# A graph layer on one core: gathers into sixteen early buffers, a rearranged end, and one gathered tile of 72 fetched row by row by ScalarE

## What was changed

- Groups 13 to 16 are gathered into the sixteen tile buffers in which early groups 6 to 9 lay, and wait for those groups instead of groups 10 to 13; groups 17 to 19 then take the ring slots that groups 11, 12 and 10 leave, so that from there on every group waits for the group three positions earlier among those in the ring.
- Tile 1 of group 3 of every third period from period 5 to 32 (ten tiles in all) isn't gathered by GpSimd. ScalarE loads its 128 indices, reads them into registers and issues one DMA of 1 KB for each row, three or eight rows a group (at most 43 a period), right after its copy of the group; two buffers alternate. The padding tile, number 831, isn't gathered at all.
- The loop bodies are now six periods long; the order of `part` beside the last groups, of the last `finish`, of the work on early groups and of the residual additions changes, and the output goes in 15 pieces that begin with one, one and two chunks. SyncE loads the edge weights in place of ScalarE, after five pieces of `x`.

```diff
+        def spare(g, t):
+            return early_b[:, (g - spare_first) * TILES + t, :]
+        def hand_use(i, r):
+            return (1 if r == 0 else 0), i + 1
+        def hand_next(i, r):
+            return (0, i + 1) if r < HAND_EVERY else (1, i + 2)
+        def has_hand(k, q, r):
+            return q == HAND_Q and r % HAND_EVERY == 0 and not (isinstance(k, int) and (k < HAND_FIRST or k >= hand_end))
...
# POOL
+            def free_after(g):
+                if known(g, EARLY, EARLY + 1):
+                    return g - EARLY + 2 + RING
+                if known(g, EARLY + 2):
+                    return 1 + RING
+                if in_spare(g):
+                    return g - spare_first + 2 * RING + 1 + RING
+                if known(g, spare_end, spare_end + 1):
+                    return g - spare_end + EARLY + 2 + RING
+                if known(g, spare_end + 2):
+                    return EARLY + 3 + RING
+                return g + 1
...
+                pool.wait_ge(passed, free_after(g))
                 carry_waits(pool)
                 for t in range(TILES):
+                    if has_hand(k, q, r) and t == HAND_T or isinstance(g, int) and g * TILES + t >= tiles:
+                        continue
+                    to = spare(g, t) if in_spare(g) else ring[:, q % RING * TILES + t, :]
                     pool.indirect_dma_start(
-                        out=ring[:, q % RING * TILES + t, 0:D], out_offset=None, in_=h_dram,
+                        out=to[:, 0:D], out_offset=None, in_=h_dram,
...
# PE
+                by_hand = has_hand(k, q, r)
+                if by_hand:
+                    buf, use = hand_use(i, r)
+                    pe.wait_ge(hand_gathered[buf], 16 * P * use)
...
-            edge_loop(pe, group, product_and_last)
+            edge_loop(pe, group, product_and_last, ((0, 1), (2,), (3, 4), (5,)))
...
# ACT
+            def hand_load_idx(k, u):
+                first = (k * (GROUPS * TILES) + (HAND_Q * TILES + HAND_T)) * P
+                act.dma_start(hand_idx[0:1, u, :], src[bass.ds(first, P)].rearrange("(a e) -> a e", a=1)
+                              ).then_inc(hand_idx_loaded[u], 16)
+            def hand_rows(k, q, i, r):
...
+                    regs = hand_regs[0:end - first]
+                    act.reg_load(regs, hand_idx[0:1, buf, first:end])
+                    for n, reg in enumerate(regs):
+                        row = act.snap(reg, min_val=0, max_val=N - 1)
+                        act.dma_start(hand[buf][first + n:first + n + 1, 0:D], h_dram[bass.ds(row, 1), :]
+                                      ).then_inc(hand_gathered[buf], 16)
...
+                act.activation(grp[:, :], group_ps[q % 2], ACT.Copy).then_inc(grp_kept, 1)
+                if not known(k, periods):
+                    hand_rows(k, q, i, r)
...
# DVE
                 if known(k, periods) and q == rest - 1:
+                    part(4, periods - 1, 1)
                     for m in (q - 1, q):
                         add(k * GROUPS + m, m, b)
...
-            edge_loop(dve, group, part)
+            edge_loop(dve, group, part, ((0,), (1,), (2, 3), ()))
```

More of the change, by code:

```diff
@@ L30 @@
 EARLY = 10
+SPARE = 4
+HAND_Q, HAND_T = 3, 1
+HAND_ROWS = (0, 8, 11, 19, 27, 35, 43)
+HAND_FIRST = 5
+HAND_EVERY = 3
+ADD_CYCLES = 3
+HAND_PARTS = (0, 43, 86, P)
 LEAD = 6
-ADDING = 24
 EARLY_BESIDE = {5: 0, 7: 1, 8: 2, 9: 3, 10: 4, 11: 5}
@@ L141, in build @@
         assert early_tiles == RING * TILES + 12 + 16
+        hand = [thr[:, 0:D + 1].bitcast(F32), flat[:, 16 * (D + 1):17 * (D + 1)]]
+        hand_idx = sb("hand_idx", [1, 2, P], I32)
         e_mv = sb("e_mv", [P, early_tiles, 2])
@@ L152, in early, with in_spare @@
             return early_b[:, t - RING * TILES - 12, :]
+        spare_first = EARLY + RING
+        spare_end = spare_first + SPARE
+        spare_in_slot = [sum(1 for g in range(spare_first, spare_end) if g % RING == k) for k in range(RING)]
+        def in_spare(g):
+            return isinstance(g, int) and spare_first <= g < spare_end
+        def spare(g, t):
+            return early_b[:, (g - spare_first) * TILES + t, :]
+        assert SPARE * TILES == 16 and spare_end <= 3 * GROUPS
         first_in_slot = [g for k in range(RING) for g in range(EARLY, EARLY + RING) if g % RING == k]
@@ L216, in build @@
         gathered = sems("gathered", RING)
+        spare_gathered = sems("spare_gathered", SPARE)
+        hand_ones = sem("hand_ones")
+        hand_idx_loaded = sems("hand_idx_loaded", 2)
+        hand_gathered = sems("hand_gathered", 2)
         sel_steps = sem("sel_steps")
@@ L234, in build @@
         blk_steps = sem("blk_steps")
+        last_inv = sem("last_inv")
         val_ready = sem("val_ready")
@@ L250, in super_of, with piece_rows, piece_view @@
             return (SUPER, P) if s < supers else (1, tail_rows)
+        pieces = [(0, 1), (1, 1), (2, 2)] + [(c, SUPER) for c in range(SUPER, full, SUPER)] + [(full, 1)]
+        def piece_rows(c, n):
+            return tail_rows if c == full else P
+        def piece_view(t, c, n, by_rows):
+            some = t[c * P:c * P + (n - 1) * P + piece_rows(c, n), :]
+            return some.rearrange("(p c) n -> p c n", c=n) if by_rows else some.rearrange("(c p) n -> p c n", c=n)
         def super_rows(t, s):
             n, rows = super_of(s)
-            return t[s * SUPER * P:s * SUPER * P + (n - 1) * P + rows, :].rearrange("(p c) n -> p c n", c=n)
+            return piece_view(t, s * SUPER, n, s > 0)
         def super_chunks(s):
@@ L267, in block_of @@
             return j * NB - margin, 0, NB
-        def edge_loop(engine, group, part):
-            def period(k, b, n, adds_residual=False):
-                for q in range(n):
-                    group(k, b, q, adds_residual)
-                    if not known(k, 0):
-                        part(q, k - 1, 1 - b)
[L277 to L289, removed]
+        CYCLE = 2 * HAND_EVERY
@@ new lines, in build, with from_pool @@
+        cycles = (periods - HAND_FIRST) // CYCLE
+        edge_tiles = -(-E // P)
+        hand_end = HAND_FIRST + cycles * CYCLE + HAND_EVERY + 1
+        assert HAND_Q % RING == 0 and CYCLE % 2 == 0 and hand_end <= periods and HAND_FIRST % 2
+        def hand_use(i, r):
+            return (1 if r == 0 else 0), i + 1
+        def hand_next(i, r):
+            return (0, i + 1) if r < HAND_EVERY else (1, i + 2)
+        def from_pool(i, r, q):
+            groups_in_period = q // RING + 1 - first_in_slot[q % RING] // RING
+            if not (isinstance(i, int) and (HAND_FIRST + CYCLE * i + r) * GROUPS + q < spare_end):
+                groups_in_period -= spare_in_slot[q % RING]
+            tiles = (2 * TILES * CYCLE) * i + TILES * (2 * (HAND_FIRST + r) + groups_in_period)
+            if known(HAND_FIRST + CYCLE * i + r, periods) and q == rest - 1:
+                tiles = tiles - (slots - edge_tiles)
+            if q % RING == HAND_Q % RING:
+                done = sum(1 for at in (0, HAND_EVERY) if r > at or (r == at and q >= HAND_Q))
+                if isinstance(i, int):
+                    tiles = tiles - max(0, 2 * i + done)
+                else:
+                    tiles = (2 * TILES * CYCLE - 2) * i + (TILES * (2 * (HAND_FIRST + r) + groups_in_period) - done)
+            return 16 * tiles
@@ new lines, in has_hand, with edge_loop, period, static_period @@
+        def has_hand(k, q, r):
+            return q == HAND_Q and r % HAND_EVERY == 0 and not (isinstance(k, int) and (k < HAND_FIRST or k >= hand_end))
+        assert rest == 4
+        def edge_loop(engine, group, part, last_slots=((0, 1), (), (), (2, 3, 4, 5))):
+            def period(i, r, n=GROUPS, adds_residual=False):
+                k = CYCLE * i + (HAND_FIRST + r)
+                b = (HAND_FIRST + r) % 2
+                for q in range(n):
+                    group(k, b, q, i, r, adds_residual)
+                    if known(k, periods):
+                        for p in last_slots[q]:
+                            part(p, k - 1, 1 - b)
+                    elif not known(k, 0):
+                        part(q, k - 1, 1 - b)
+            def static_period(k, n=GROUPS):
+                i, r = divmod(k - HAND_FIRST, CYCLE)
+                period(i, r, n, 2 <= k < HAND_FIRST)
+            for k in range(HAND_FIRST):
+                static_period(k)
+            with engine.Fori(0, ADD_CYCLES) as i:
+                for r in range(CYCLE):
+                    period(i, r, adds_residual=True)
+            with engine.Fori(ADD_CYCLES, cycles) as i:
+                for r in range(CYCLE):
+                    period(i, r)
+            for k in range(HAND_FIRST + cycles * CYCLE, periods):
+                static_period(k)
+            static_period(periods, rest)
@@ L313, in load_edges_rest, with load_weights @@
                              a[(full_rb * P + rest_rows) * P:E].rearrange("(t e) -> t e", t=1)).then_inc(loaded, 16)
+            def load_weights():
```

(163 more changed lines are left out.)

## What the kernel has to compute

```python
h = relu(layernorm(x))
e = concat([h[src], h[dst]]) @ W1 + b1
mean_agg = seg(e) / max(deg, 1)
s = seg(abs(w)) + 1e-8;  wn = w / s[dst]          # w = edge_attr_2[:, 0]
dir_av = seg(e * abs(wn));  dir_dx = abs(seg(e * wn) - h)
out = (concat([h, mean_agg, dir_av, dir_dx]) @ W2 + b2) * node_vec1
out = relu(batchnorm(out) * gamma + beta)
result = x + h + out                               # seg: sum over the edges of a destination
```

## Where the time went without the edit

| | before |
|---|---|
| median of 3 runs | 1140.27 us (1139.39 to 1144.11) |
| the profiled execution, its time | 1144.11 us |
| the profiled execution, its span | 1142.3 us |
| POOL busy | 806.3 us (71%) |
| PE busy | 813.1 us (71%) |
| DVE busy | 654.1 us (57%) |
| ACT busy | 263.9 us (23%) |
| share of the chain that ended last | POOL 38%, issue 26%, PE 14%, DMA 9% |

### Profiler output for the unedited kernel

One profiled execution on the slowest core, in us unless ns is written; L12 is line 12 of the kernel. 1 busy time (PEld: TensorE's weight loads), 2 busy tenths in 40 slices (PEclk: granted clock), 3 DMA queues, 4 the chain that ended last, 5 costly groups with the idle time before them and its releaser, 6 DMA issues.

```text
span 1142.3 us, 18071 instructions
## 1 busy us (share of the span) xinstructions
PE 813.1 (71%) x4997; PEld 634.6 (56%) x4997; DVE 654.1 (57%) x1785; ACT 263.9 (23%) x530; POOL 806.3 (71%) x853
## 2 busy tenths in 40 slices
PE   2058778867777778777777777767877877677775
PEld 1036566656555566565565655555655656456565
DVE  6956555555555555555555555555555555555556
ACT  5862111111111111111111101111111111111106
POOL 5764777777777777777777777777777777777700
PEclk9999898898988988899899889999888888999997
DMA  9965445444455555545544444445554554444405
GB/s 330 312 193 155 131 140 143 140 144 134 141 144 143 142 144 141 143 141 145 141 122 135 141 139 137 141 141 144 144 143 144 142 144 143 142 143 130 127 10 225
DMA packets 103306, 170.89 MB, mean 150 GB/s; under 512 B 16779, under 2 KB 72045, under 8 KB 103277
## 3 DMA queue, kind: packets, MB, share of 16 engines
q0 software_dynamic: 39936, 109.11, 33.4%
q1 hardware_dynamic: 61403, 60.58, 17.4%
q10 hardware_dynamic: 1938, 0.85, 0.3%
HBM read 156.84 MB, written 13.64 MB: 149 GB/s over the span
## 4 chain that ended last, share of the span: by engine, by line
POOL 38%; issue 26%; PE 14%; DMA 9%; DVE 5%; ACT 4%; DVEq 1%; SPq 1%; POOLq 0%; ACTq 0%
POOL ring L462 38%; DMA ring<-h_rows,idx 8%; PE bank L540 6%; PE bank L558 3%; PE bank L565 2%; PE bank L551 1%; ACT y_t L759 1%; ACT y_t L672 1%; PE bank L552 1%; DVEq L1034 1%; DMA xh<-in_x 1%; DVE spread_b L971 1%; ACT ring L693 1%; DVE acc L956 0%; DVE early_stats L815 0%
## 5 line engine op out<-in xcount | busy, mean ns | idle before, releaser
L462 POOL DMA_INDIRECT ring<-h_rows,idx x792 | 762.0, 962 | 257.6 <-issue 231.6
L540 PE MATMUL bank<-ring,sel 128*64 128x257 f32 x1608 | 241.4, 423 | 271.7 <-DMA ring<-h_rows,idx 232.2
L956 DVE TENSOR_TENSOR acc<-acc,bank 128x189 f32 x416 | 146.1, 351 | 319.6 <-PE bank L552 195.4
L540 PEld LDWEIGHTS bank<-ring,sel 128*64 128x64 f32 x1608 | 112.0, 144 | 348.7 <-issue 159.4
L725 ACT ACTIVATE grp<-bank 128x257 f32<-128x257 f32 x208 | 80.5, 387 | 777.0 <-PE bank L552 777.0
L565 PE MATMUL bank<-acc,w 128*128 128x182 f32 (+2 forms) x840 | 158.8, 336 | 1.4 <-ACT acc L748 1.4
L558 PE MATMUL bank<-acc,w 128*128 128x182 f32 (+2 forms) x840 | 156.6, 342 | 0.0
L558 PEld LDWEIGHTS bank<-acc,w 128*128 128x128 f32 x840 | 146.9, 214 | 0.0
L565 PEld LDWEIGHTS bank<-acc,w 128*128 128x128 f32 x840 | 141.0, 207 | 1.9 <-ACT acc L748 1.9
L551 PE MATMUL bank<-ident,grp 128*128 128x128 f32 x416 | 102.2, 332 | 9.4 <-DVE acc L956 9.1
L971 DVE TENSOR_TENSOR spread_b<-spread_b,bank 128x364 f32<-128x364 f32 (+2 forms) x105 | 55.3, 526 | 87.6 <-PE bank L558 80.2
(11 more groups left out here) (98 smaller groups left out, 547.4 us busy)
## 6 DMA issues: line engine op xcount, KB each, us to landing
acc<-first_sums SPq DMA_DIRECT2D x34, 819.0 KB, 5.7
ring<-h_rows,idx POOLq DMA_INDIRECT x792
xh<-in_x SPq DMA_DIRECT2D x12, 512.0 KB, 12.0
h_rows<-y_t SPq DMA_DIRECT2D x12, 512.0 KB
out<-xh SPq DMA_DIRECT2D x12, 512.0 KB
h_rows_sb<-h_rows SPq DMA_DIRECT2D x33, 182.0 KB
sn<-in_node_vec SPq DMA_DIRECT2D x33, 91.0 KB, 3.4
w<-in_L_gnn_W SPq DMA_DIRECT2D x1, 1024.0 KB, 7.9
```

The source lines that it names most:

```text
L462: pool.indirect_dma_start(out=ring[:, q % RING * TILES + t, 0:D], out_offset=None, in_=h_dram, in_offset=bass.IndirectOffsetOnAxis(ap=idx[ ...
L540: last = pe.matmul(group_ps[q % 2][u * COLS:(u + 1) * COLS, :], sel[:, q % 2, t, :], early(g * TILES + t) if was_early else ring[:, q % RI ...
L956: dve.tensor_tensor(to, to, turned[:, :, u, 0:SEL].rearrange("p h (v n) -> p v h n", v=SUMS), ALU.add).then_inc(added, 1)
```

## Timing with the edit

The edit cost 9.5% of the run time.

The changed kernel took 1249.31 us (median of 4 runs, 1247.83 to 1250.8) against 1140.58 us (4 runs): a ratio of 1.095, 95% interval 1.092 to 1.098. It is 109 us slower; 1108 us were forecast.

The account below looks back on a forecast made before the run. The prediction took GpSimd's issue of gathers to bound the long middle. Savings of 13.8 us (eleven gathers), 12 us (the wait) and 6 us (the end) made 32 us: 1140.3 - 32 = 1108 us, range 1098 to 1123.

Parts of the forecast that it names:

- That GpSimd bounds the middle, 1.25 us a gather: Long middle: GpSimd's gathers bound it at 1.25 us each; eleven gathers leaving GpSimd were to save 13.8 us.
- the price of a row on ScalarE's queue: ScalarE's row fetches: about 0.35 us a row expected, against 0.52 us a row that ScalarE could pay.
- The way to the other side: ScalarE's row fetches: at 0.8 us a row, 340 us more, time near 1450 us; chance of slower 0.06.
- With the copy ahead of the rows: ScalarE in each group: the copy goes before the row fetches, which were expected to fit; no separate size given.
- GpSimd's wait of 12.58 us for a ring slot near 98 us: Group 13's wait for TensorE to sum group 10 should go, thanks to spare buffers; counted as 12 us.
- the dense work at the end: Work of the block before the last, 11.4 us: doing much before the last rows land should save 6 us.

## Review

### Why the prediction was wrong

The change made the kernel 109 us slower, and the main cause is that ScalarE's queue became the bottleneck of the middle. A row fetched by ScalarE occupies it for 0.64 us, 0.24 us to load the row's index into a register and 0.40 us to issue its DMA, where the prediction's own sum of ScalarE's idle time gave it 0.52 us a row (777.0 us before 208 copies, 7.2 rows a copy). A period that GpSimd's 24 gathers had set at 30.1 us took 34.2 us. With the row fetches alone taken out the kernel took 1128.6 us, 121 us less than the change; with all row DMAs kept but the registers loaded once before the loop, 1115.7 us; with half of the rows a period, 1116.6 us. At 0.40 us a row with 43 rows a period, or at 0.64 us with 22, the work fits; at 0.64 us with 43 rows it does not.

- **That GpSimd bounds the middle, 1.25 us a gather:** right. Taking ten gathers from it, where ScalarE has room, gave 12.9 us for 12.5 (1115.7 us with the registers loaded once, 1128.6 us with no rows fetched by ScalarE).
- **The step that failed:** the price of a row on ScalarE's queue, "I expect about 0.35 us, which fits." It was guessed between two DMA instructions of the profile, 0.23 and 0.56 us, as if a row were one instruction. A row is a register's share of a load from on-chip memory, register arithmetic, a move and the DMA. The issue measured 0.40 us, near the guess; the load of the index was not in the sum, and it measured 0.24 us. Its like stood in the trace of before, in the two lines under this list.
- **The way to the other side named the right mechanism:** a row that costs 0.8 us, more than ScalarE has, and a time near 1450 us. With the measured price its own formula gives (0.64 - 0.52) x 43 x 28 = 144 us above 1108, 1252 us; 1249 us were measured. That this is so near is partly luck: the kernel whose queue fits took 1115.7 us and not 1108, the loss above it was 134 us and not 144, and the same rows at the same price cost 53 us less when they were issued behind ScalarE's dense work, so the room isn't a fixed 0.52 us. The chance of 0.06 for it was too small for a margin of 0.17 us on a price that no row showed.
- **"With the copy ahead of the rows"** protects the copy of its own group, but not what stands behind the rows, ScalarE's dense work and its next copy. TensorE waited 133.4 us for ScalarE's absolute value, against 1.4 us before. With the rows put behind the dense part the kernel took 1196.5 us, 53 us less: the row issues then run while ScalarE's long activation (1.8 us) is still in progress, which they could not in the order of the change. How much of the 53 us comes of that was not separated.
- **GpSimd's wait of 12.58 us for a ring slot near 98 us, and the dense work at the end, 18 us together:** both terms happened in the trace (12.3 us, and 5.7 us from the last sums to the end), but the kernel without row fetches, which has both and one gather less, gained only 12.4 us by medians. Its steps from gather to gather were 4.0 us longer in all, for a cause that stays open; the rest is within the spread of the runs (1127 to 1134 us, before 1138 to 1144 us).

Register loads in the trace of before (duration min/median/max in ns):

```profile
L1034 DVEq TENSOR_LOAD <-bases x70: 526/1113/2824, 64.1 to 1086.3; - x70
```
```profile
L348 SPq TENSOR_LOAD <-seg_at x34: 435/441/460, 82.8 to 1052.0; - x34
```

VectorE loads up to six registers at a time, with a median of 1.11 us, and SyncE single ones in 0.44 us. Even VectorE's 1.11 / 6 = 0.19 us a register, added to the 0.35 us, gives 0.54 us, which doesn't fit into 0.52 us.

TensorE's lower granted clock in the changed kernel (0.81 in the middle, 0.91 before) goes with its waits and lengthens its products. Sixteen of them took 4.15 us in the changed kernel at a mean granted clock of 0.59, most of it at the lower level (1.2 GHz), after a wait of 2.2 us; before, sixteen took 2.63 us at 1.00 (2.4 GHz). With the registers loaded once the clock is 0.91 again in the middle, so it followed from the loss and did not begin it; how much it added was not tried apart.

### What to carry to other kernels

An engine's busy share can leave out its queue (ScalarE showed 21% busy while its queue held 38% of the chain that ended last): ask for the register loads, moves and DMA issues by line before giving an idle engine work that consists of them, and price one unit from all its instructions, the load of the index among them. Work moved off a bottleneck gains its full price there while it fits elsewhere, and can cost many times that when it doesn't: here ten gathers were worth 13 us, and the queue that overflowed cost 134 us more than the one that did not. So leave a margin, and try first at half the amount.

### What the runs showed of the hardware

On ScalarE a register load from on-chip memory took time in proportion to its registers, from 0.72 us for three and with a median of 1.93 us for eight. The price is not the same everywhere: VectorE took 1.11 us for six, SyncE 0.44 us for one. With the row fetches put behind the dense work, ScalarE's queue went on loading registers and issuing DMAs beside a long activation (a load of 0.88 us from 533.4 us and issues from 534.40 us, within an activation of 533.41 to 535.21 us). And 1280 DMAs of 1 KB each, next to the gathers, slowed the gathers by nothing that the time shows: with the registers loaded once, so that they read the same eight rows, the kernel took 1115.7 us, 12.9 us less than without them, against 12.5 us for the ten gathers that they replace.
